# First cross attention: the output product of a group made in three products of rounded parts and remainders, chunk by chunk between the heads' values

## The edit

`oT` and the float32 `wo` of this stage go. ScalarE writes each chunk of heads rounded (`o_hi`), VectorE writes the remainder (`o_lo`), each in two alternating buffers. `wo` comes in at the beginning of the stage on SyncE's queue, and GpSimd splits it into `wo_hi` and `wo_lo` during samples 1 to 5. The output product is the sum of high by high, high by low and low by high, into both output tiles; the products of a chunk come between the heads' values of later chunks.

```diff
-        self.m = kit.buffers(stack, wv=([P, FC, INNER], F32), wo=([P, NP_, D], F32), bo=([P, D], F32))
+        out = {} if keyed else dict(wo=([P, NP_, D], F32))
+        self.m = kit.buffers(stack, wv=([P, FC, INNER], F32), **out, bo=([P, D], F32))
...
-        engine.dma_start(m.wo[:], w_out.rearrange("(a p) n -> p a n", p=P)).then_inc(self.loaded, 16)
...
+        with ExitStack() as before:
+            raw_out = kit.buffers(before, wo=([P, NP_, D], F32)).wo
...
-            st, oT=([P, NP_, GT], F32), mix=([P, FC, H, GT], F32), r_hi=([P, 2, KF, D], F32R), r_lo=([P, 2, KF, D], F32R),
+            st, o_hi=([P, 2, 2 * GT], F32R), o_lo=([P, 2, 2 * GT], F32R), wo_hi=([P, NP_, D], F32R), wo_lo=([P, NP_, D], F32R), mix=([P, FC, H, GT], F32), r_hi=([P, 2, KF, D], F32R), r_lo=([P, 2, KF, D], F32R),
...
+                sp.dma_start(raw_out[:], d.Wout.rearrange("(a p) n -> p a n", p=P)).then_inc(s.wo_in, 16)
...
+                def heads_low(c, k):
+                    dve.wait_ge(s.o_hi, c + 1)
+                    nc.vector.tensor_tensor(m.o_lo[:, k, :], head_bank[k], m.o_hi[:, k, :].bitcast(F32), ALU.subtract).then_inc(s.o_lo, 1)
+
                 def tile_heads(i):
-                    dve.wait_ge(s.o_ps, LAST * (NP_ // 2) + (2 * i + 2))
-                    nc.vector.tensor_copy(m.oT[:, PER:NP_, i * P:(i + 1) * P], head_bank[1].rearrange("p (a t) -> p a t", a=PER)).then_inc(s.o_dve, 1)
+                    for half in range(2):
+                        heads_low(LAST * CHUNKS + 2 * i + half, half)
...
-                    for i in range(1, NP_ // 2, 2):
-                        dve.wait_ge(s.o_ps, g * (NP_ // 2) + (i + 1))
-                        nc.vector.tensor_copy(m.oT[:, 2 * i:2 * i + 2, :], head_bank[i % 2].rearrange("p (a t) -> p a t", a=2)).then_inc(s.o_dve, 1)
+                    for i in range(CHUNKS):
+                        heads_low(g * CHUNKS + i, i % 2)
...
+                def out_high():
+                    hold(pool, s.wo_in, 16, s.passed_pool)
+                    nc.gpsimd.tensor_copy(m.wo_hi[:], raw_out[:]).then_inc(s.wo_hi, 1)
+
+                def out_low(part):
+                    pool.wait_ge(s.wo_hi, 1)
+                    nc.gpsimd.tensor_tensor(m.wo_lo[:, part], raw_out[:, part], m.wo_hi[:, part].bitcast(F32), ALU.subtract).then_inc(s.wo_lo, 1)
...
+                        if n == 1:
+                            out_high()
+                        if 2 <= n < 6:
+                            out_low(slice((n - 2) * NP_ // 4, (n - 1) * NP_ // 4))
...
+                def heads_high(c, k):
+                    act.wait_ge(s.o_ps, c + 1)
+                    nc.scalar.copy(m.o_hi[:, k, :], head_bank[k]).then_inc(s.o_hi, 1)
+
                 def tile_heads(i):
-                    act.wait_ge(s.o_ps, LAST * (NP_ // 2) + (2 * i + 1))
-                    nc.scalar.copy(m.oT[:, 0:PER, i * P:(i + 1) * P], head_bank[0].rearrange("p (a t) -> p a t", a=PER)).then_inc(s.o_act, 1)
+
+                    act.wait_ge(s.x_ps, LAST * (GT // P) + i)
+                    for half in range(2):
+                        heads_high(LAST * CHUNKS + 2 * i + half, half)
...
+                    if g == 0:
+                        act.wait_ge(s.wo_lo, 4)
+                    past(act, s.x_ps, g * (GT // P))
+                    for i in range(CHUNKS):
+                        if i % 2 == 0 and is_in(GB):
                             exps(g * GB + GB, i // 2)
-                        act.wait_ge(s.o_ps, g * (NP_ // 2) + (i + 1))
-                        nc.scalar.copy(m.oT[:, 2 * i:2 * i + 2, :], head_bank[i % 2].rearrange("p (a t) -> p a t", a=2)).then_inc(s.o_act, 1)
+                        if i >= 2:
+                            act.wait_ge(s.outs, g * (CHUNKS - 1) + (i - 1))
+                        heads_high(g * CHUNKS + i, i % 2)
...
+                def out_terms(out, high, low, pr):
+                    for at, (rows, w) in enumerate(((high, m.wo_hi), (high, m.wo_lo), (low, m.wo_hi))):
+                        mm = nc.tensor.matmul(out, rows, w[:, pr, :], start=(pr == 0 and at == 0), stop=(pr == NP_ - 1 and at == PARTS - 1), skip_group_check=True)
+                    return mm
+
                 def project(g):
                     pe.wait_ge(s.mix0, (g + 1) * GB)
                     pe.wait_ge(s.mix1, (g + 1) * GB)
 
                     pe.wait_ge(s.lns, (g + 1) * GB + 2)
-                    for i in range(NP_ // 2):
+
+                    def heads(i):
                         if i >= 2:
-                            pe.wait_ge(s.o_dve if i % 2 else s.o_act, g * (NP_ // 4) + i // 2)
+                            pe.wait_ge(s.o_lo, g * CHUNKS + i - 1)
                         for pr in (2 * i, 2 * i + 1):
                             for half in range(2):
                                 h = 2 * pr + half
@@ -1329,12 +1364,28 @@
                                                           wm.wv[:, f, h * DH:(h + 1) * DH], m.mix[:, f, place(h), :], start=(f == 0), stop=(f == FC - 1),
                                                           skip_group_check=True)
                         mm.then_inc(s.o_ps, 1)
-                    for i in range(GT // P):
-                        for pr in range(NP_):
-                            if i == 0 and pr % 2 == 0:
-                                pe.wait_ge(s.o_dve if pr // 2 % 2 else s.o_act, g * (NP_ // 4) + (pr // 4 + 1))
-                            mm = nc.tensor.matmul(out_bank[i][:, 0:D], m.oT[:, pr, i * P:(i + 1) * P], wm.wo[:, pr, :], start=(pr == 0), stop=(pr == NP_ - 1))
-                        mm.then_inc(s.x_ps, 1)
+
+                    def outs(i):
+                        if g == 0 and i == 0:
+                            pe.wait_ge(s.wo_hi, 1)
+                            pe.wait_ge(s.wo_lo, 4)
+                        pe.wait_ge(s.o_lo, g * CHUNKS + i + 1)
+                        for t in range(GT // P):
+                            for a in range(2):
+                                part = slice(a * GT + t * P, a * GT + (t + 1) * P)
+                                mm = out_terms(out_bank[t][:, 0:D], m.o_hi[:, i % 2, part], m.o_lo[:, i % 2, part], 2 * i + a)
+                            if i == CHUNKS - 1:
+                                mm.then_inc(s.x_ps, 1)
+                        if i < CHUNKS - 1:
+                            mm.then_inc(s.outs, 1)
+
+                    heads(0)
+                    heads(1)
+                    for i in range(2, CHUNKS):
+                        outs(i - 2)
+                        heads(i)
+                    outs(CHUNKS - 2)
+                    outs(CHUNKS - 1)
 
                 def tile_heads(t):
                     done = LAST * GB + (t + 1) * (GB // 2)
@@ -1342,6 +1393,8 @@
                     pe.wait_ge(s.mix1, done)
                     pe.wait_ge(s.lns, B)
                     for i in range(2):
+                        if t > 0:
+                            pe.wait_ge(s.o_lo, LAST * CHUNKS + i + 1)
                         for pr in range(PER * i, PER * (i + 1)):
                             for half in range(2):
                                 h = 2 * pr + half
@@ -1354,8 +1407,9 @@
                 def tile_sum(t):
                     for pr in range(NP_):
                         if pr % PER == 0:
-                            pe.wait_ge(s.o_dve if pr else s.o_act, LAST * (NP_ // 4) + (t + 1))
-                        mm = nc.tensor.matmul(out_bank[1 - t][:, 0:D], m.oT[:, pr, t * P:(t + 1) * P], wm.wo[:, pr, :], start=(pr == 0), stop=(pr == NP_ - 1))
+                            pe.wait_ge(s.o_lo, LAST * CHUNKS + 2 * t + pr // PER + 1)
+                        part = (slice(None), pr // PER, slice(pr % PER * P, (pr % PER + 1) * P))
+                        mm = out_terms(out_bank[1 - t][:, 0:D], m.o_hi[part], m.o_lo[part], pr)
```

More of the change, by code:

```diff
@@ L961, in __init__ @@
                                   g_x=([P, D], F32), b_x=([P, D], F32))
-            self.loaded, self.count = kit.semaphore(f"{stage}_loaded"), 16 * 5
+            self.loaded, self.count = kit.semaphore(f"{stage}_loaded"), 16 * 4
         else:
@@ L966, in __init__, with load @@
             self.loaded, self.count = kit.semaphore(f"{stage}_loaded"), 16 * 2
-    def load(self, engine, w_v, w_out, bias):
+    def load(self, engine, w_v, bias):
         m, mk, d = self.m, self.mk, self.kit.dram
         engine.dma_start(m.wv[:], w_v.rearrange("(f p) n -> p f n", p=P)).then_inc(self.loaded, 16)
-        engine.dma_start(m.wo[:], w_out.rearrange("(a p) n -> p a n", p=P)).then_inc(self.loaded, 16)
         engine.dma_start(m.bo[:], bias.partition_broadcast(P)).then_inc(self.loaded, 16)
@@ L1002, in cross_keyed @@
         m = named({**front.m._asdict(), **own._asdict()})
-        later = kit.sems(stage, "r_hi r_lo s_ps ntop p rmass normed tail pT_ps p_hi p_lo t_hi t_lo mix_ps mix0 mix1 o_ps o_act o_dve x_ps")
```

(13 more changed lines are left out.)

## The computation

```python
def xattn(x, latents, ...):                  # 64 samples: 257 context rows, 32 latents, width 256
    xn, ln = layernorm(x), layernorm(latents)
    q = ln @ Wq                              # 16 heads of 64
    k, v = split(concat(xn @ Wkv, ln @ Wkv))
    attn = softmax(rmsnorm(q) * scale @ rmsnorm(k).T)
    out = attn @ v                           # (32, 16 * 64) a sample
    return out @ Wout + bout                 # Wout: (1024, 256)
x = x + xattn(ctx_1024, layernorm(x), ...)   # the stage of this change
# then a self attention, a mixture of experts, a second cross attention,
# a second self attention and a last block, each added to x
```

## The kernel as it stood

| what | value |
|---|---|
| time, median of 3 runs | 2494.2 us (2488.66 to 2495.02) |
| the profiled execution's own time | 2492.39 us |
| its span in the profile | 2490.6 us |
| TensorE (PE) busy, share of the span | 2362.4 us, 95% |
| VectorE (DVE) busy | 1734.7 us, 70% |
| ScalarE (ACT) busy | 1263.8 us, 51% |
| GpSimd (POOL) busy | 1271.4 us, 51% |
| granted clock of TensorE, mean | 0.979 |
| TensorE busy from 420 to 1060 us, in the cross attention | 639.83 of 640.00 us |
| output product, groups 1 to 7 (line 1336) | 50.2 us |
| heads' values, groups 1 to 7 (line 1328) | 50.3 us |

### One profiled run, no edit

The page is one execution under the profiler, slowest core; times in us unless marked ns, Lnnn a source line. Parts: engine busy times, 40 slices in busy tenths (PEclk is TensorE's granted clock), DMA queues, the critical chain, the costliest instruction groups (busy, mean ns, idle before and its releaser), DMA issues. The chain is left out here.

```text
span 2490.6 us, 63925 instructions
## 1 busy us (share of the span) xinstructions
PE 2362.4 (95%) x24906; PEld 1856.0 (75%) x24906; DVE 1734.7 (70%) x3951; ACT 1263.8 (51%) x2806; POOL 1271.4 (51%) x1400
## 2 busy tenths in 40 slices
PE   7999999999999999998788998799999999999998
PEld 3557788888888888886456587678888888887566
DVE  6887878787878778784676833656656655654886
ACT  4656656565656666564332333444445445443333
POOL 6864545454545454544662254766346536322455
PEclk9999999999999999999897999899999999999999
DMA  5332212121211111111005278633234324210001
GB/s 193 144 145 50 65 36 53 32 52 34 51 41 44 42 42 42 42 34 38 3 4 184 64 238 295 195 98 104 62 85 107 76 68 98 71 47 27 3 4 38
DMA packets 224783, 189.86 MB, mean 76 GB/s; under 512 B 89314, under 2 KB 212643, under 8 KB 224483
## 3 DMA queue, kind: packets, MB, share of 16 engines
q1 hardware_dynamic: 211186, 154.32, 20.7%
q0 software_dynamic: 9216, 27.28, 4.5%
q10 hardware_dynamic: 4080, 4.16, 0.6%
HBM read 151.37 MB, written 34.31 MB: 75 GB/s over the span
## 5 line engine op out<-in xcount | busy, mean ns | idle before, releaser
L1804 PE MATMUL banks<-rowsT,qk 128*128 128x257 f32 x1024 | 243.2, 380 | 2.0 <-ACT prob L1709 1.4
L299 ACT ACTIVATE ksq<-kT 128x512 f32<-128x512 f32 x256 | 161.0, 629 | 123.7 <-DVE kT L254 121.3
L271 POOL TENSOR_SCALAR rkb<-rkb 128x1024 f32<-128x1024 f32 x64 | 178.0, 2781 | 82.7 <-ACT rkb L311 78.0
L1166 POOL TENSOR_TENSOR prob<-score,rmass 128x96 f32<-128x96 f32 x256 | 87.2, 370 | 253.6 <-DVE rmass L1071 253.6
L346 PE MATMUL banks<-x_hi,wk_hi 128*128 128x256 f32 x1024 | 214.8, 290 | 1.4 <-DVE kT L254 1.0
L1804 PEld LDWEIGHTS banks<-rowsT,qk 128*128 128x128 f32 x1024 | 189.4, 190 | 28.7 <-issue 1.8
L346 PE MATMUL banks<-x_hi,wk_lo 128*128 128x256 f32 x1024 | 206.4, 283 | 0.0
L346 PE MATMUL banks<-x_lo,wk_hi 128*128 128x256 f32 x1024 | 205.9, 282 | 0.4 <-DVE x_lo L246 0.3
L254 DVE COPY kT<-banks 128x512 f32<-128x512 f32 x256 | 176.1, 688 | 43.0 <-PE banks L346 41.2
L1199 ACT ACTIVATE score<-score,ntop 128x289 f32<-128x289 f32 x256 | 135.4, 530 | 135.2 <-DVE ntop L1067 135.0
L1616 POOL DMA_INDIRECT parts<-scratch_expert,address x128 | 132.7, 1037 | 90.9 <-DVE residual L1509 45.6
(11 more groups left out here) (365 smaller groups left out, 6412.1 us busy)
## 6 DMA issues: line engine op xcount, KB each, us to landing
rowsT<-in_ctxT SPq DMA_DIRECT2D x64, 257.0 KB, 3.0
wgu<-in_expert_gu SPq DMA_DIRECT2D x64, 256.0 KB, 3.9
rows<-in_ctx SPq DMA_DIRECT2D x64, 256.0 KB, 3.3
raw<-in_ctx SPq DMA_DIRECT2D x61, 256.0 KB, 2.7
scratch_qT<-qT SPq DMA_DIRECT2D x16, 512.0 KB, 2.6
scratch_kT<-kT SPq DMA_DIRECT2D x16, 512.0 KB, 3.1
q<-scratch_qT SPq DMA_DIRECT2D x64, 128.0 KB
kT<-scratch_kT SPq DMA_DIRECT2D x64, 128.0 KB
```

The lines of the kernel that those rows point to most:

```text
L271: nc.gpsimd.tensor_scalar(m.rkb[:, :, 0:ROWS], m.rkb[:, :, 0:ROWS], 1e8, None, ALU.min).then_inc(s.rkb, 1)
L299: nc.scalar.activation(m.ksq[:, 2 * i:2 * i + 2, :], m.kT[:, k, 2 * i:2 * i + 2, 0:ROWS], ACT.Square).then_inc(s.ksq, 1)
L1166: nc.gpsimd.tensor_tensor(m.prob[:, c, ROWS:ROWS + PARTS * S].rearrange("p (i k) -> p i k", i=PARTS), m.score[:, c, ROWS:ROWS + S].unsquee ...
L1804: mm = nc.tensor.matmul(score[h][:, c - h * HALF, 0:CTX], m.qk[:, f, j, c * BT:(c + 1) * BT, :].rearrange("p h q -> p (h q)"), m.rowsT[:, ...
```

## Expected

TensorE was taken to bound the first cross attention; 1 us from seven groups, 0.3 from the last and 1.5 from the start made about 3 us less, so 2491 us, range 2484 to 2499.

## Measured

Run time stayed within half a per cent, up by 0.19%.

| what | before | after |
|---|---|---|
| median of 20 runs | 2494.81 us | 2499.63 us |
| lowest and highest | 2488.66 to 2500.3 us | 2493.24 to 2505.33 us |
| span of the profiled execution | 2490.6 us | 2497.7 us |
| TensorE busy | 2362.4 us | 2365.8 us |
| VectorE busy | 1734.7 us | 1748.7 us |

The ratio of after to before is 1.0019, with a 95% interval of 1.001 to 1.0028: the kernel became slower by 0.19%, 4.8 us by the medians (2.5 to 7.0 us by the interval). The two profiled executions differ by 7.1 us: the one before took 2492.39 us, 2.4 us less than its median, and the one after 2499.48 us, its median. Single executions of one kernel lie up to 12 us apart, so that difference counts less than the medians. Inside the first cross attention, though, most samples take 13.5 us in both traces, to a few hundredths of a microsecond, and there the time can be followed piece by piece.

The account below looks back on a forecast made before the run.

Parts of the forecast that it names:

- a term the prediction set to zero: Splitting the weights on GpSimd, about 8 us over five batches, was claimed to fit its idle time.
- The products themselves: Output product at a group's end: 48 rounded products, 0.23 to 0.24 us per two, 5.8 us instead of 6.83 us.
- The heads' values between them: Heads' values at the end of a group of eight batches: 7.1 us, or 1.78 us a chunk, on TensorE.
- saving of 1.07 us: TensorE at each group's end: 1.07 us less from rounded output products, 7.5 us in seven groups, most given back.
- The waits at the hand-overs: TensorE idle for the rounding and subtraction chain: 0.4 us after the second chunk, 0.3 us after the fourth.
- The later statistics of VectorE: Behind a group's end, VectorE's normalizing, additions and statistics come up to 0.3 us later before the next key copies.
- The predicted gain of 0.1 to 0.2 us a group: What remains of each group's saving after waits and VectorE's delay; about 1 us in seven groups.
- The start: ScalarE stood 6.79 us in DMA issues; one 1 MB load fewer may return 1 to 2 us.
- the sum of the prediction: Whole kernel: 1 + 0.3 + 1.5, about 3 us less, inside the scatter of the runs.
- The last group: Some 0.5 us more saved per tile; the first tile's goes into a softmax wait, the second gives about 0.3 us.

## Looking back

### Why the prediction was wrong

The prediction was 2491 us, 3 us less than before, at most 2499 us; the median measured is 2499.63 us, 4.8 us more than before.

**The main cause is a term the prediction set to zero.** It said that splitting the weights on GpSimd, about 8 us of work, "fits its idle time" and so costs nothing. It cost TensorE 5.12 us, most of the 6.62 us by which this stage became longer in the traces. The work does fit: GpSimd has 8.2 us more by its durations (one rounding of 2.15 us, four subtractions of 1.51 to 1.53 us). But VectorE's normalizing of context rows (line 240, `rows` and the bias `b_x`, both from SBUF), which comes up just after each of these operations has begun, is held until it is over: a pair takes 2.39 us beside the rounding and 1.78 us beside each subtraction, against 0.88 us in the kernel before, and the held instruction ends 0.28 us after GpSimd's each time. The delays are 1.5 us and four times 0.9 us. The kernel before showed the same: VectorE's instructions of line 236 took up to 1.19 us in place of 0.48 beside GpSimd's usual subtraction, and ended 0.28 us after it.

These delays reach TensorE at once. Its transposes of context rows wait for line 240, and the third of the four parts of its key products, which is written to the PSUM bank of the first, waits for VectorE's copy of the first. In sample 2 the transposes begin 1.97 us behind the scores' start instead of 1.37 us, and the third part of the key products is preceded by a wait of 0.87 us. That is 0.6 and 0.9 us, which is the 1.50 us that the sample grew. Over the five samples TensorE loses 5.12 us, where before it had not been idle at all. The two traces agree in granted clock (1.00), in DMA and in the number of instructions on TensorE and VectorE, which leaves GpSimd's five instructions as the difference. The trace shows the overlap, the hold and the waits; no separate run takes the splitting out. The Trainium skill, "GPSIMD Engine Reference", section "Key points", says that GpSimd shares its SBUF interfaces with VectorE, with contention for VectorE instructions in a 2-port perf mode or with two SBUF inputs. The trace agrees: the pair of line 240, with two such inputs, went from 0.88 to 2.39 us, and a VectorE subtraction with one of its inputs in PSUM kept its 0.69 us beside GpSimd's usual subtraction.

**The products themselves were sized too low.** The prediction took the 48 rounded products of a group at the pace inside a long row of their like, 5.8 us. They took 6.3 us (1.62, 1.62 and 3.06 us). The heads' values between them took 7.6 us where 7.1 us was taken: a chunk between rounded products needs 1.93 us instead of 1.78, and the first product behind a chunk is followed after 0.22 us, the others after 0.12. Together that is 1.0 us a group, nearly the whole saving of 1.07 us. TensorE now changes five times within a group's end between the heads' values and the output product; before it changed once. These changes are between float32 and rounded products, and also between weight tiles of 128x64 and of 128x128. In the kernel before, where both products were float32, the first output product was also followed 0.10 us late (after 0.32 us, the next ones after 0.22), so the kind of product is not shown to be what costs the time.

**The waits at the hand-overs were smaller than said.** The first was said to be 0.4 us and was 0.22 us in the group shown, 0.19 to 0.27 us in the seven; the last was said to be 0.3 us and shows as 0.1 us in the step between two products. The later statistics of VectorE cost about 0.15 us in the key products behind the group's end. The predicted gain of 0.1 to 0.2 us a group became a loss of 0.08 to 0.35 us, 1.17 us in seven.

**The start gave less than was said, and it did not last.** One load fewer was said to return 1 to 2 us. It let ScalarE begin 4.91 us earlier (the issue of the load behind it took 0.49 us instead of 4.55), and TensorE's second batch of query products began at 21.60 us instead of 22.36. The lead of 0.85 us held to 179 us. Then the granted clock fell for about 3.4 us (0.50 from 180 to 183 us, that is the level of 1.2 GHz), behind a wait of TensorE for VectorE of 1.39 us. The kernel before had the same wait of 1.39 us, and its clock stayed at 1.00, so the wait alone does not explain the fall. The stretch from 180 to 182 us after, then before:

```profile
180.00:182.00 2.00, 2.00 (x11) 2.00 (x11) 0.00 (x0) 0.84 (x2) 0.00 (x0) 0.50 0.97 393
```

```profile
180.00:182.00 2.00, 2.00 (x18) 2.00 (x19) 0.42 (x1) 1.12 (x2) 0.31 (x1) 1.00 0.65 262
```

By 190 us the lead was gone, and the stage's first scores came 0.11 us later than before, where the sum of the prediction had counted on a gain of 1.5 us. The fall of the clock is seen in one execution; whether it comes every time is open.

**The last group.** The saving in the first tile's products (3.72 to about 3.1 us) went into a wait, as was said: TensorE stood 1.69 us for the softmax against 0.78 us before. The end of the stage gained 0.23 us, where 0.3 us was said.

**The sum.** Losses of 5.12 and 1.17 us, 0.22 us already behind at sample 2, small parts and the 0.23 us gained at the end put the traced stage 6.62 us behind; the medians of the runs say 4.8 us, with 2.5 to 7.0 us by their interval. The stages behind this one, whose code is the same, move the difference by more than that: in the second cross attention the execution after is 0.82 us ahead, and at the end it is 7.1 us behind. TensorE's granted clock differs there (1.00 from 2360 to 2420 us before, 0.94 from 2360 to 2422 us after). So it is chance that 7.1 us and 6.62 us lie close together, and how much of the 4.8 us comes from this stage no run shows. Without the term of the splitting the same ledger would stand 1.5 us behind instead of 6.6; that this would have been measured is inferred and not shown.

### What to carry to other kernels

An engine's idle time is no proof that work placed there is free: look at which instructions of the other engines will lie beside it, and whether the same overlap already shows a stretched duration in the trace (here 1.38 us against 0.87 us). Compare the ends of the two as well as their lengths: where the stretched one always ends a fixed time after the other, it is held, and the price is what is left of the other operation. When one row of products is cut up and put between others, count the changes in TensorE's order as well as the products; here five changes in place of one took back nearly all of a saving of 1.07 us. By this reading, work that is done once, such as splitting weights, should be put where the neighbouring engine reads PSUM or waits; that was not tried here.

### What the runs showed of the hardware

- A VectorE operation of 128x256 with two inputs in SBUF, which takes 0.48 us (a pair 0.88 us), took up to 2.00 us beside a GpSimd rounding of 128x2048 that lasted 2.15 us. The longest of this line before took 0.84 us. Beside GpSimd subtractions of 128x512 it took 1.38 or 1.39 us. In all five cases it ended 0.28 us after GpSimd's operation, and so did 52 such operations of line 236 in the kernel before (0.28 or 0.29 us, at 0.78 to 1.19 us). A VectorE subtraction with one input in PSUM kept its 0.69 us beside such a GpSimd subtraction. In the view of this line after (duration in ns, least, median and most; first and last start):

```profile
L240 DVE SCALAR_TENSOR_TENSOR rows<-rows,rstd,b_x x128: 471/482/1997, 133.7 to 1118.2; 128x256 f32<-128x256 f32 x128
```

- The first rounded product behind float32 products with weights of 128x64 was followed by the next after 0.22 us, the others after 0.12 us, and a chunk of 16 float32 instructions between rounded products took 1.93 us against 1.78 us. With float32 on both sides the first was followed after 0.32 us, the next ones after 0.22 us.
- GpSimd took 2.15 us to round 128x2048 values and 1.51 to 1.53 us to subtract 128x512, against 1.30 us for its usual subtraction of that size. The longer ones began while VectorE's line 236 was running; whether that held them is not shown.
